# A sequence mixer and an expert layer on one core: the D term as diagonal products on TensorE, and the last mixer pass joined with the first shared block

**Profile.** How to read it: one execution, slowest core, us unless ns; L and a number is a source line. 1 busy time by engine, 2 the same in 40 slices (tenths; PEclk the granted TensorE clock), 3 DMA queues, 4 the chain that set the end, 5 groups by cost and what they waited for, 6 DMA issues and landing times.

```text
span 745.8 us, 14089 instructions
## 1 busy us (share of the span) xinstructions
PE 681.5 (91%) x4102; PEld 585.7 (79%) x4102; DVE 559.3 (75%) x1149; ACT 407.7 (55%) x902; POOL 451.7 (61%) x799
## 2 busy tenths in 40 slices
PE   3778999999899999899998797889899999999977
PEld 2647778888688887788887565678799999998866
DVE  5455888887988879989689765568677777775786
ACT  4565576867767667668676343673244344343321
POOL 3331756856668788588885876634265565564750
PEclk9979999999999999999999989999999999999999
DMA  6010001111120130120120105583355544321934
GB/s 213 1 30 1 0 29 58 58 55 67 58 86 29 64 108 13 60 100 30 58 86 0 44 23 211 129 206 115 103 157 181 178 117 129 116 88 46 380 128 170
DMA packets 39721, 69.42 MB, mean 93 GB/s; under 512 B 5469, under 2 KB 29406, under 8 KB 39392
## 3 DMA queue, kind: packets, MB, share of 16 engines
q1 hardware_dynamic: 33168, 51.60, 21.6%
q0 software_dynamic: 6480, 16.92, 6.9%
HBM read 39.91 MB, written 29.51 MB: 93 GB/s over the span
## 4 chain that ended last, share of the span: by engine, by line
PE 65%; DVE 11%; POOL 10%; ACT 6%; issue 6%; DMA 1%; SPq 0%; DVEq 0%; POOLq 0%; ACTq 0%
PE bank L895 5%; PE bank L910 4%; PE ebank L97 4%; PE ebank L99 3%; PE ebank L98 3%; PE bank L97 3%; PE ebank L1672 3%; PE ebank L1670 3%; PE ebank L1671 3%; PE bank L99 3%; PE bank L98 3%; DVE acc L1093 3%; PE bank L886 2%; PE bank L879 2%; PE ebank L1698 2%
## 5 line engine op out<-in xcount | busy, mean ns | idle before, releaser
L1093 DVE SCALAR_TENSOR_TENSOR acc<-bank,vecs,acc 128x509 f32<-128x509 f32 x144 | 107.6, 748 | 11.9 <-ACT acc L984 7.7
L1959 POOL DMA_INDIRECT picked_outputs<-stage,dest x71 | 69.7, 981 | 65.6 <-DVE stage L1916 60.8
L895 PEld LDWEIGHTS bank<-xdt,mix 128*128 128x128 f32 x512 | 63.7, 196 | 15.9 <-issue 15.9
L421 POOL DMA_INDIRECT sorted_tokens<-xn,slot x60 | 62.8, 1047 | 18.0 <-issue 13.4
L1782 ACT ACTIVATE sv<-ebank 128x176 f32<-128x176 f32 x71 | 22.6, 318 | 89.8 <-PE ebank L1672 89.8
L910 PE MATMUL bank<-wo_n,yt 128*128 128x256 f32 x256 | 64.0, 395 | 2.1 <-ACT yt L998 2.1
L895 PE MATMUL bank<-xdt,mix 128*128 128x128 f32 (+1 forms) x512 | 61.9, 275 | 0.0
L910 PEld LDWEIGHTS bank<-wo_n,yt 128*128 128x128 f32 x256 | 49.2, 198 | 9.7 <-ACT yt L998 2.8
L1264 POOL TENSOR_TENSOR xcd<-xdt,decay 128x512 f32<-128x512 f32 x32 | 35.3, 1105 | 32.9 <-PE bank L886 19.3
L1903 DVE TENSOR_TENSOR sv<-ebank,sv 128x176 f32<-128x176 f32 x71 | 24.3, 342 | 38.9 <-ACT sv L1782 38.9
L963 ACT ACTIVATE decay<-bank 128x512 f32<-128x512 f32 x64 | 35.1, 595 | 30.3 <-PE bank L829 30.2
(11 more groups left out here) (283 smaller groups left out, 2277.2 us busy)
## 6 DMA issues: line engine op xcount, KB each, us to landing
stage<-sorted_tokens SPq DMA_DIRECT2D x71, 130.0 KB, 2.1
u_ln<-u_in SPq DMA_DIRECT2D x8, 512.0 KB, 4.4
u_res<-u_in SPq DMA_DIRECT2D x8, 512.0 KB, 4.5
wr_h<-picked_outputs SPq DMA_DIRECT2D x8, 512.0 KB, 14.0
x_between_phases<-x_kept SPq DMA_DIRECT2D x6, 512.0 KB, 2.9
normalised_between<-xt SPq DMA_DIRECT2D x6, 512.0 KB, 5.3
ws_raw<-normalised_between SPq DMA_DIRECT2D x6, 512.0 KB, 5.5
x_in<-x_between_phases SPq DMA_DIRECT2D x6, 512.0 KB, 6.4
```

Source lines behind the costliest of these rows:

```text
L421: G.indirect_dma_start(self.xs_d, bass.IndirectOffsetOnAxis(self.slot[:, j, at:at + 1], 0), self.xn[:, b, c, :], None).then_inc(self.scatt ...
L895: last = nc.tensor.matmul(bank[5][:, cols], mix[:, j % 2, h, :], xdt[:, j % 2, cols], start=True, stop=True)
L1093: sig(V.scalar_tensor_tensor(acc[:, g, late:], bank[g][:, 0:TOK - late], vecs[:, tap:tap + 1], acc[:, g, late:], ALU.mult, ALU.add), conv_ ...
L1959: G.indirect_dma_start(y_d, bass.IndirectOffsetOnAxis(dest[:, t:t + 1], 0), yo[:, t % DEEP, :], None, bounds_check=2 * PICK - 1, oob_is_er ...
```

**Timings so far.**

| | before |
|---|---|
| median of 3 runs | 744.66 us (743.25 to 746.47) |
| the profiled execution, its own time / its span | 747.52 us / 745.8 us |
| busy TensorE, its weight loads, VectorE, ScalarE, GpSimd | 681.5, 585.7, 559.3, 407.7, 451.7 us |
| mean granted TensorE clock (1.0 is full) | 0.968 |
| first 55 us: TensorE busy, clock | 33.68 us, 0.88 |
| the chain that ended last: TensorE, VectorE, GpSimd, ScalarE | 65%, 11%, 10%, 6% |
| D term, GpSimd add (line 1279) | 32 of 1,285 ns, 41.1 us |

**Computes.**

```python
# mixer
zxbcdt = einsum('bld,ed->ble', layernorm(u), in_proj_w)      # z, xBC, dt
xBC    = silu(causal_conv(xBC, 4 taps))                       # x (512), B (128), C (128)
dtv    = softplus(dt + dt_bias)
Y_diag, Y_off = ...                                           # inside a chunk, and from the state before it
y = (Y_diag + Y_off) + D[:, None] * xh                        # the D term, one D per head
y = y * silu(z)
y = y * rsqrt(mean(y * y) + EPS) * norm_w
x = u + einsum('bld,ed->ble', y, out_proj_w)
# experts, on xf = layernorm(x)
out = x + swiglu(xf, sw1, sw2, sw3) + sum over the 2 picked experts of weight * swiglu(xf, rw1[e], rw2[e], rw3[e])
```

**Change tried.** The D term is no longer a product on VectorE and a sum on GpSimd. Four diagonal matrices `skip` (128 x 128, D of a head on the diagonal) are made once, and TensorE multiplies x with them into the same PSUM bank as the 8 head products, which now write 64 columns each instead of 128 and accumulate. The PSUM banks are shared by the mixer and the experts, so that LAST holds the up products, gates and splits of the first shared block (three-character names in LAST, as H00) between its own pieces. The orders FRONT, LAST, GAP and TAIL are new; BODY is the same with W taken out. Two of the final sums move from VectorE to GpSimd, and loads and stores at the end come in another order. The first two convolution blocks of the first set may now run ahead of z, which has banks of its own for that set.

```diff
         FRONT = {
-            "PE": "X0 Z0 Z1 Z2 Z3 B0 B1 B2 B3 G0 B4 B5 E0 S0 S1 A0+ S2 Y0+ X0+ S3 Z0+ A1+",
+            "PE": "X0 Z0 B0 Z1 B1 Z2 Z3 B2 B3 B4 G0 B5 E0 A0+ S0 S1 S2 X0+ Y0+ A1+ S3 Z0+",
...
         BODY = {
...
-            "POOL": "I0 P0 T0 W1 Y2 I1 D0 W2 T1 I2 A3 O0 I3 V0 I4 Y3 O1 I5 B0+ T2 W3 Y0+ A0+ O2 U0 T3 W0+ A1+ "
-                   "O3 L0+ Y1+ U1 A2+",
+            "POOL": "I0 P0 T0 Y2 I1 D0 T1 I2 A3 O0 I3 V0 I4 Y3 O1 I5 B0+ T2 Y0+ A0+ O2 U0 T3 A1+ O3 L0+ Y1+ U1 A2+",
         }
         LAST = {
-            "PE": "A2 Y1 T0 Y2 O0 M0 A3 T1 K0 O1 Y3 T2 O2 T3 O3 R1",
-            "ACT": "H0 T0 H1 H2 Q0 M0 O0 A3 T1 O1 T2 R0 H3 O2 T3 O3",
-            "DVE": "Y0 A1 A2 P0 Y1 T0 Q0 H0 Y2 T1 H1 A3 T2 K0 R0 H2 Y3 T3 R1 H3 R2",
-            "POOL": "P0 T0 Y2 W1 W2 Y3 A3 T1 T2 O0 W3 O1 O2 T3 O3 H0",
+            "PE": "A2 T0 O0 Y1 Y2 M0 A3 T1 K0 O1 Y3 T2 H00 O2 H01 T3 R1 O3 H02",
+            "ACT": "H0 T0 H1 H2 Q0 M0 O0 A3 T1 H3 O1 R0 T2 S00 G00 O2 T3 S01 O3 S02 G01",
+            "DVE": "Y0 A1 T0 A2 H0 P0 H1 Y1 Q0 Y2 T1 H2 A3 T2 K0 R0 H3 Y3 R1 G00 T3 L00 G01 R2 G02 L01",
+            "POOL": "P0 Y2 T0 Y3 A3 T1 T2 O0 O1 H0 O2 T3 O3",
         }
...
+                    need(pe, y_sum, *before)
...
+                    for b in range(KI):
+                        nc.tensor.matmul(bank[5][:, b * P:(b + 1) * P], xs[:, par, b, tok], skip[:, b, :],
+                                         start=b == 0, stop=False)
                     need(pe, mix_ready, s, j + 1)
                     need(pe, xdt_ready, s, j + 1)
-                    need(pe, y_sum, *before)
                     for h in range(H):
-                        cols = slice(h * HD, min((h + 2) * HD, DI))
-                        last = nc.tensor.matmul(bank[5][:, cols], mix[:, j % 2, h, :],
-                                                xdt[:, j % 2, cols], start=True, stop=True)
+                        cols = slice(h * HD, (h + 1) * HD)
+                        last = nc.tensor.matmul(bank[5][:, cols], mix[:, j % 2, h, :], xdt[:, j % 2, cols],
+                                                start=False, stop=h == H - 1)
                     sig(last, yd_ps)
...
-                    need(dve, y_skip, *two_before)
-                    sig(V.tensor_tensor(heads(xd[:, j % 2, :]), heads(bank[3][:, :]),
-                                        per_head(vecs[:, V_D:V_D + H]), ALU.mult), xd_ready)
...
                 elif kind == "T":
-                    need(dve, y_skip, s, j + 1)
+                    need(dve, y_sum, s, j + 1)
...
+            for b in range(KI):
+                V.tensor_tensor(skip[:, b, :].rearrange("p (h d) -> p h d", d=HD),
+                                ident[:, :].rearrange("p (h d) -> p h d", d=HD),
+                                vecs[:, V_D + 2 * b:V_D + 2 * b + 2].unsqueeze(2).to_broadcast([P, 2, HD]),
+                                ALU.mult).then_inc(wo_ready.handle, 1)
...
-                elif kind == "W":
-
-                    need(pool, y_sum, s, j + 1)
-                    sig(G.tensor_tensor(y[:, j % 2, :], y[:, j % 2, :], xd[:, j % 2, :], ALU.add), y_skip)
...
-        Y_ORDER = [4, 5, 0, 6, 1, 7, 2, 3]
+        Y_ORDER = [4, 5, 6, 2, 7, 3, 0, 1]
+        POOL_SUMS = [4, 5, 6, 7, 0, 1]
+        VECTOR_SUMS = [2, 3]
+        STORES = [4, 5, 2, 3, 6, 0, 1, 7]
...
         GAP = {
-            "PE": "H00 H01 D00 H02 H10 H11 D01 M H12 K D02 D10 H20 R H21 D11 D12 H22 D20 N D21 H30 H31 D22 "
-                   "H32 D30 D31 D32",
+            "PE": "D00 D01 H10 H11 D02 H12 M D10 K D11 H20 H21 R H22 N D12 H30 D20 H31 D21 H32 D22 D30 D31 D32",
...
         TAIL = {
...
-            "POOL": "C4 C5 C6 C7",
+            "POOL": "C4 C5 C6 C7 C0 C1",
         }
...
+        def h_bank(i, j, up):
+
+            return bank[up if i == 0 else 2 + 2 * up + turn(i, j)]
```

More of the change, by code:

```diff
@@ L128, in __init__ @@
         self.nc, self.NS = nc, NS
+        self.last = {}
+        self.bank = [ctx.enter_context(nc.psum_tensor(f"bank{i}", [P, 512], F32)) for i in range(8)]
         self.REG = NS * TOK + P
@@ L186, in __init__ @@
         self.b_ps = sem("b_ps", NB)
+        self.decay_ready = sem("decay_ready", 2 * CH)
         self.wh_ready = sem("e_wh_ready")
@@ L496, in mixer @@
         ident, neg_half, x1, x1_ready = r.ident, r.neg_half, r.x1, r.x1_ready
+        u_ln = sb("u_ln", [P, CH, DM])
+        xn = sb("xn", [P, CH, DM])
+        acc = sb("acc", [P, 2, TOK])
+        cum = sb("cum", [P, P], F32R)
+        cum_q = sb("cum_q", [P, P])
+        cum_s = sb("cum_s", [P, P])
+        v_dt = sb("v_dt", [P, CH, H])
+        pos = sb("pos", [P, CH, H])
+        nab = sb("nab", [P, CH, H])
+        ex = sb("ex", [P, CH, H])
+        den = sb("den", [P, CH, H])
+        rcp = sb("rcp", [P, CH, H])
+        ratio = sb("ratio", [P, CH, H])
+        ratio2 = sb("ratio2", [P, CH, H])
         win_h, win_l, xnt_h, xnt_l, z_ps, b_ps = r.wide_h, r.wide_l, r.xnt_h, r.xnt_l, r.z_ps, r.b_ps
@@ L509, in mixer @@
         exp_a = sb("exp_a", [P, CH, H])
-        u_ln = sb("u_ln", [P, CH, DM])
         bst = sb("bst", [P, CH, 6])
@@ L515, in mixer @@
         rstd = sb("rstd", [P, CH])
-        xn = sb("xn", [P, CH, DM])
         sz = sb("sz", [P, 2, CH, DI])
@@ L521, in mixer @@
         carried2 = sb("carried2", [P, NB, TAPS - 1])
-        acc = sb("acc", [P, 2, TOK])
         xs = sb("xs", [P, 2, NB, TOK])
[L525 to L532, removed]
         poly = sb("poly", [P, 2, CH, H])
@@ L538, in mixer @@
         nb = sb("nb", [P, CH])
-        cum = sb("cum", [P, P], F32R)
-        cum_q = sb("cum_q", [P, P])
-        cum_s = sb("cum_s", [P, P])
         at_q = sb("at_q", [P, H, P], F32R)
@@ L548, in mixer @@
         xdt = sb("xdt", [P, 2, DI])
-        xd = sb("xd", [P, 2, DI])
+        skip = sb("skip", [P, KI, P])
         xcd = sb("xcd", [P, DI])
@@ L564, in mixer @@
         wo_f = stage[:, KD * WIN:KD * WIN + KI * DM].rearrange("p (k n) -> p k n", k=KI)
-        bank = [ctx.enter_context(nc.psum_tensor(f"bank{i}", [P, 512], F32)) for i in range(8)]
+        bank = r.bank
         vec_in = sem("vec_in")
@@ L613, in mixer @@
         seg_ps = sem("seg_ps", 2 * CH)
-        decay_ready = sem("decay_ready", 2 * CH)
+        decay_ready = r.decay_ready
         cb_ps = sem("cb_ps", CH)
@@ L619, in mixer @@
         xdt_ready = sem("xdt_ready", CH)
-        xd_ready = sem("xd_ready", CH, ahead=True)
         mix_ready = sem("mix_ready", CH, ahead=True)
@@ L629, in mixer @@
         y_sum = sem("y_sum", CH, ahead=True)
-        y_skip = sem("y_skip", CH, ahead=True)
         y_gated = sem("y_gated", CH)
@@ L648, in mixer, with z_bank, step @@
         FRONT = {
[4 rows of a table removed]
[4 rows of a table added]
         }
         BODY = {
[L655 to L658, removed]
+            "PE": "A2 Z1 Z2 Z3 T0 B0 Y1 B1 O0 B2 Y2 M0 T1 A3 B3 O1 G0 B4 B5 K0 T2 Y3 S0 A0+ O2 E0 R1 S1 X0+ S2 Y0+ S3 "
+                  "A1+ T3 Z0+ O3",
+            "ACT": "Z1 Z2 Z3 D0 B0 T0 B1 B2 Q0 O0 M0 T1 A3 B3 G0 O1 B4 N0 B5 T2 R0 C0 S0 A0+ E0 O2 S1 S2 X0+ S3 T3 A1+ "
+                   "Z0+ O3 A2+",
             "DVE": "X0 Y0 A1 T0 A2 P0 D0 N0 B0 Y1 B1 Q0 T1 B2 Y2 A3 B3 G0 T2 B4 K0 B5 R0 Y3 R1 A0+ T3 R2 L0+",
-            "POOL": "I0 P0 T0 W1 Y2 I1 D0 W2 T1 I2 A3 O0 I3 V0 I4 Y3 O1 I5 B0+ T2 W3 Y0+ A0+ O2 U0 T3 W0+ A1+ "
-                   "O3 L0+ Y1+ U1 A2+",
+            "POOL": "I0 P0 T0 Y2 I1 D0 T1 I2 A3 O0 I3 V0 I4 Y3 O1 I5 B0+ T2 Y0+ A0+ O2 U0 T3 A1+ O3 L0+ Y1+ U1 A2+",
         }
         LAST = {
[4 rows of a table removed]
-        }
-        def step(piece, order, i, par, left):
[4 rows of a table added]
+        }
+        def z_bank(n, g):
+            return bank[g if n else 4 + g]
+        def step(piece, order, i, par, left, shared=None):
             for name in order.split():
                 kind, j = name[0], int(name[1])
+                if len(name.rstrip("+")) == 3:
+                    shared[kind](j, int(name[2]))
+                    continue
                 if kind in "PQMKRU":
@@ L695, in run @@
                 step(piece, BODY[name], s // 2, s % 2, NS - 1 - s)
-            step(piece, LAST[name], (NS - 1) // 2, 1, 0)
+            r.last[name] = lambda shared: step(piece, LAST[name], (NS - 1) // 2, 1, 0, shared)
         @block.sync
@@ L754, in free23 @@
                     else:
-                        need(pe, xd_ready, s, j + 1)
+                        need(pe, xdt_ready, s, j + 1)
                 elif kind == "M":
@@ L803, in piece @@
                     need(pe, dt_step, n, DT_ALL)
+                    if n == 0:
+                        need(pe, z_ready, 0, 2 * CH)
                     for k, mask in enumerate((ones, causal)):
@@ L842, in piece @@
                         for k in range(KD):
-                            last = product(nc, bank[g][:, 0:ZH], xnt_h[:, k, tok], xnt_l[:, k, tok],
+                            last = product(nc, z_bank(n, g)[:, 0:ZH], xnt_h[:, k, tok], xnt_l[:, k, tok],
```

(90 more changed lines are left out.)

**Forecast.** The prediction took TensorE to bound the steady steps. It summed +16 (D term) - 11 (last pass and stretch before the tiles) - 4 (opening) - 4 (tail) = -3 us, hence about 742 us, range 728 to 758.

**After the run.** Run time went up by 1.7%.

The changed kernel took 759.03 us (median of 4 runs, 754.93 to 760.88) against 745.0 us for the kernel before: ratio 1.0173, 95% interval 1.0139 to 1.0207. Run again on another occasion, it took 756.75 us against 746.03 us: ratio 1.0148, interval 1.0116 to 1.0181. It is slower by 11 to 14 us.

A forecast was written before the change was run, and what follows sets the result against it.

The forecast's parts named there:

- the D term: Steady steps: diagonal products add 24 us over seven steps, the shorter path to y returns perhaps 8 us, leaving about +16 us.
- the edges: Outside the steady steps: last pass and stretch before the expert tiles -11 us, opening -4 us, tail -4 us.
- TensorE sets the pace: Steady steps: TensorE busy 47.93 of 48 us, so added products count; work taken from GpSimd and VectorE is mostly off the path.
- Halving the columns of the head products: Head products on TensorE: should save almost nothing, as the weight load sets the pace; 8 columns still cost 0.21 us each.
- Starting the first convolution earlier gives 4 us: Opening 55 us, where TensorE is busy 33.7 us: an earlier first convolution may give -4 us.
- The last mixer pass, joined with the first shared block: Last pass and stretch before the expert tiles: 8.4 us of up products move into the pass; -11 us, its diagonal products included.
- Two final sums moved to GpSimd shorten the tail: Tail, idle 9.6 of 49 us: two sums moved to GpSimd may give -4 us.
- The way to slower that the forecast named as its strongest: Steady steps regain no idle time, the full 24 us stays, edges return only 12 us: 757 us; chance of slower overall 0.32.

**Why the prediction of 742 us was wrong.**

The main cause of the slowdown is the D term on TensorE. With the D term alone put back on VectorE and GpSimd the changed kernel took 742.5 us in place of 756.8 us; with the D term alone moved, the old kernel took 757.5 us in place of 745.7 us. Everything else in the change together is worth 3.5 us (746.0 to 742.5 us). The forecast was +16 us for the D term and -19 us for everything else, which it called the edges: the opening, the last pass with its own diagonal products, the stretch up to the tiles, the tail. So the D term came out near its forecast, and the forecast failed because the edges gave back 3.5 us in place of 19 us.

**In the mixer's steady steps, one for each set of four chunks, TensorE sets the pace, so the products count there: right, with the net cost a little too high.** The forecast was 24 us of diagonal products in seven steps, 8 us of it given back, +16 us. Four products cost 0.89 us per chunk (0.86 us forecast). In the six steps between the transposes for the second and the eighth set, 24 chunks, they are 21.4 us. With the products left out and nothing in their place these steps took 294.8 us, with them 312.0 us, with the old D term in the new orders 300.7 us. So 17.2 us lie on the path, 5.9 us come back from the relieved engines, and 11.3 us remain; another 2.1 us fall in the seventh step and the last pass. The forecast took the pace from one step in which TensorE was busy 47.93 of 48 us, but over the six steps it was idle for 10.6 us in that kernel, 8.1 us with the old D term in the new orders, and 2.8 us with the products: part of them filled idle time. At 309.2 of 312.0 us there is little left to fill.

**Halving the columns of the head products, the eight products of a chunk that share a PSUM bank with the diagonal ones, saves almost nothing: right.** They took 1.73 us per chunk with 128 columns and with 64.

**Starting the first convolution earlier gives 4 us: mis-sized.** With the old D term, the changed kernel reaches the transposes for the eighth set at 349.1 us, the kernel before at 357.7 us, 8.6 us later. The stretch up to the transposes for the second set fell from 56.8 us to 47.2 and 48.2 us in two traces, but 4.2 us of that is the first chunk's share of y, which the new order puts behind them. No run moved the convolution alone.

**The last mixer pass, joined with the first shared block, and the stretch from there up to the routed tiles give 11 us: this step failed.** The forecast counted TensorE's idle time there (7.8 and 11 us) as time to be had, and moved 8.4 us of up products from the second stretch into the first. Last pass and stretch together, from the eighth set's transposes to the first tile, took 168.8 us before and 169.5 and 172.7 us after; with the old D term 167.8 us, a gain of 1.0 us. TensorE's work in the stretch did shrink, from 58.8 us to 51.6 us, but its idle time grew, from 11.5 us to 15.6 us (18.4 us in the second trace). The chain of waits of the changed kernel shows what runs there (start us, us, what; L424 issues a scatter, L299 writes the last set's normalised tokens), and the timeline of TensorE how it waits for it:

```profile
464.56 1.32 POOL sorted_tokens L424
...
467.45 7.16 DMA sorted_tokens<-xn,slot
...
479.41 6.53 DMA sorted_tokens<-xn,slot
...
486.05 0.61 ACT xn L299
```

```profile
486.70 2.80 PE L262 MATMUL bank<-ident,xn 128*128 128x128 f32 x8 [7.31 <-ACT xn L299]
```

The last set's tokens may be normalised only when the scatters from the same buffer have landed, and these start when the last set's x1 is there. From the last sum into x1 to the transposes of these tokens it took 26.1 us before and 25.2 and 26.2 us after. From there to the tables of the routing it took 27.8 us before and 27.9 and 28.2 us after; there the new order of VectorE has the tables two gate pieces later (behind G31, before behind G22). Less work for TensorE shortened neither. With the first block's products moved behind the last pass the kernel took 764.9 us in place of 756.8 us, so the joining is worth 8.1 us within the new orders; the two legs were then 31.2 and 31.8 us long, and the stretch 77.7 us, 7.5 us more than before with the same block in it. So the new form of the stretch lost about what the joining saves. Why is open: the later place of the tables and of the transposes is one candidate, but no run moved them alone, and 2.7 us of the 7.5 us are busy time of TensorE at a lower granted clock (0.89 against 0.95).

**Two final sums moved to GpSimd shorten the tail, the stretch behind the last routed tile, by 4 us: this step failed too, in its sign.** The tail grew from 59.7 us to 64.5 and 64.1 us, and with the old tail put back (orders, sums, loads and stores) it was 59.8 us, the whole 751.2 us in place of 756.8. The forecast took the sums off VectorE and left out what GpSimd's adds do to VectorE's other work. GpSimd adds from 697.4 to 730.3 us after, from 694.9 to 718.5 us before; its last adds, changed kernel and before:

```profile
724.14 6.14 POOL L2009 TENSOR_TENSOR x_in<-x_in,stage 128x1024 f32<-128x1024 f32 x2
```

```profile
711.84 6.67 POOL L1973 TENSOR_TENSOR x_kept<-x_kept,wr_h 128x1024 f32<-128x1024 f32 x2
```

VectorE's timeline in that time, changed kernel (L1865 and L1913 read two SBUF tiles, L1909 one PSUM bank and one SBUF tile; 128 x 512 each):

```profile
702.78 5.67 DVE L1865 TENSOR_TENSOR xnt_l<-ws_raw,xnt_h 128x512 fp32r<-128x512 f32 x2
708.38 2.87 DVE L1913 TENSOR_TENSOR g_l<-sv,g_h 128x512 fp32r<-128x512 f32 x1
711.17 0.68 DVE L1909 TENSOR_TENSOR sv<-bank,sv 128x512 f32<-128x512 f32 x1
...
716.33 5.65 DVE L1865 TENSOR_TENSOR wr_l<-xt,wr_h 128x512 fp32r<-128x512 f32 x2
721.89 0.68 DVE L1909 TENSOR_TENSOR sv<-bank,sv 128x512 f32<-128x512 f32 x1
722.50 2.23 DVE L1913 TENSOR_TENSOR g_l<-sv,g_h 128x512 fp32r<-128x512 f32 x1
```

A split with both operands in SBUF takes 2.8 us beside GpSimd's adds, and 0.68 us without them; the product that reads PSUM keeps its 0.68 us. The same four splits of the kernel before ran ahead of GpSimd's first add and behind its last:

```profile
692.37 1.29 DVE L1832 TENSOR_TENSOR xnt_l<-ws_raw,xnt_h 128x512 fp32r<-128x512 f32 x2
...
720.49 1.28 DVE L1832 TENSOR_TENSOR wr_l<-xt,wr_h 128x512 fp32r<-128x512 f32 x2
```

TensorE waits for the split of g behind them (722.50), and its longest wait in the tail, in both kernels for a split of g, grew (changed kernel, then before):

```profile
724.87 0.55 PE L97 MATMUL bank<-wide_h,g_l 128*128 128x256 f32 x1 [5.67 <-DVE g_l L1913]
```

```profile
719.21 0.36 PE L97 MATMUL ebank<-wide_h,g_l 128*128 128x256 f32 x1 [3.73 <-DVE g_l L1880]
```

So the splits came to stand beside the adds in two ways: VectorE's new order has the first pair later, and GpSimd still adds when the second pair comes. This is read from the timelines; no run moved the two sums without the orders, so how the 4 to 5 us divide between the two is open.

The Trainium skill, page "GPSIMD Engine Reference", section "Key points", says that GpSimd shares its SBUF interfaces with VectorE, with contention for VectorE instructions with two SBUF inputs. This trace agrees (2.8 against 0.68 us).

**The way to slower that the forecast named as its strongest, 757 us, came near the time by luck.** It had all 24 us of products in the steady steps stay and the edges give back 12 us. The runs put the D term at 14.2 us and the edges at 3.5 us: both were too large by about 9 us, and the errors cancel in the sum.

**What to carry to other kernels.**

Where one engine sets a steady step, work moved onto it from engines with idle time is mostly paid for. Here 17.2 of 21.4 us lay on the path, 5.9 us came back from the engines that were relieved, and about half of the work remained as a loss. Price such work by the distance between two starts on the busy engine, and take that engine's idle time over many steps, as a single one showed hardly any. Idle time of an engine in a stretch that waits for scatters and small dependent steps was not had by taking work from that engine: with 7 us less for TensorE the stretch came out 3.1 us shorter in one trace and 0.1 us longer in the other. Measure the legs of the chain first. A sum moved from VectorE to GpSimd is not free for VectorE while its other work reads two SBUF tiles, and an order that puts such work beside GpSimd's adds costs the same.

**What the runs showed of the hardware that was not expected.**

VectorE's f32 operations on two SBUF tiles of 128 x 512 took 2.8 us in place of 0.68 us while GpSimd added 128 x 1024 tiles (2.6 to 3.1 us each), about as long as one such add; operations that read one operand from PSUM were not slowed. The kernel before met it too: two of its sums on VectorE (128 x 1024, both operands in SBUF) took 6.2 us as a pair beside GpSimd's adds and 2.5 us as a pair without them. The twelve splits of g in the tail took 1.04 us each on average there, after the change 1.28 us.
